# A graph and attention kernel in float32 parts: one staging place for each weight, and later weights prepared between the first gate operations

## The edit

Each weight has a staging place of its own: the three with two halves keep the three old ones, the seven others take the tiles that later hold the attention probabilities of one head each. No load waits for another weight; the order of issue is xT of batch 0, u3, xT of batch 1, x of both, adjT, w4, all biases as one load, w3, w5, u5, the mask, the rows of bv and bo, wq, wk, wv, wo. ScalarE and VectorE prepare u3, adjT and w4 ahead of the first gate step, and the rest between gate steps. The waits for x and xT are now separate, the mask is made after the first step of pair 0, and GpSimd no longer waits for the biases at its start.

```diff
-        SETUP = range(len(gated_weights))
+        SETUP = ("u3", "adjT", "w4")
-        AT_STEP = {1: range(len(gated_weights), len(all_weights) - 1),
-                   2: range(len(all_weights) - 1, len(all_weights))}
+        AFTER_SCALAR = {("a_hi", 0, 1): ("w3",), ("r_tanh", 0, 0): ("w5",), ("r_tanh", 0, 1): ("u5",),
+                        ("h_hi", 1, 1): ("wq", "wk", "wv"), ("cand", 2, 1): ("wo",)}
+        AFTER_VECTOR = {("a_lo", 0, 1): (("w3",), ("w5", "u5", "wq")), ("rh", 0, 0): (("w5",), ()),
+                        ("rh", 0, 1): (("u5",), ()), ("h_lo", 1, 1): (("wq", "wk", "wv"), ()),
+                        ("m", 2, 1): (("wo",), ())}
+        loaded = {name: sem("loaded_" + name) for _, name, _ in all_weights}
+        spare = iter(range(HEADS))
+        staged = {name: stage[("w4", "w3", "w5").index(name)] if chunks > C else probsT[:, next(spare)]
+                  for _, name, chunks in all_weights}
...
-            load_pair(0)
-            for n, (src, _, chunks) in enumerate(all_weights):
-                if n >= 3:
-                    sp.wait_ge(lo_ready, 4 if n == order_of["u5"] else n - 2)
-                sp.dma_start(stage[n % 3][:, 0:chunks, :],
-                             src.rearrange("(c p) n -> p c n", p=P)).then_inc(stage_loaded[n % 3], 16)
-                if n == 2:
-                    for m, bias in enumerate((w3b, w4b, w5b, u3b, u5b, bq, bk)):
-                        sp.dma_start(raw_bias[:, m, :], bias).then_inc(small_loaded, 16)
...
+            load_xT(0, 0)
+            load_weight("u3")
+            load_xT(0, 1)
+            load_x(0, 0)
+            load_x(0, 1)
+            for name in ("adjT", "w4"):
+                load_weight(name)
+            sp.dma_start(raw_bias[:], biases).then_inc(bias_loaded, 16)
+            for name in ("w3", "w5", "u5"):
+                load_weight(name)
+            sp.dma_start(mask[:], adj.rearrange("(c p) n -> p c n", p=P)).then_inc(mask_loaded, 16)
+            sp.dma_start(bv_rows[:], bv.partition_broadcast(P)).then_inc(rows_loaded, 16)
+            sp.dma_start(bo_rows[:], bo.partition_broadcast(P)).then_inc(rows_loaded, 16)
+            for name in ("wq", "wk", "wv", "wo"):
+                load_weight(name)
...
+            prepare(SETUP[0:1])
             for c in range(C):
                 split_xT(0, c)
             for n in range(C):
                 split_x(0, n)
-            prepare(SETUP)
+            prepare(SETUP[1:2])
+            sum_halves(("w4",))
+            prepare(SETUP[2:])
...
+            nc.vector.tensor_scalar(bias_z[:], bias_z[:], 0.5, None, ALU.mult).then_inc(bias_ready, 1)
+            sum_halves(("w3",))
...
+                    if first(pairs[lag]):
+                        split_now, sum_now = AFTER_VECTOR.get((name, a, b), ((), ()))
+                        prepare(split_now)
+                        sum_halves(sum_now)
+                        if (name, a, b) == ("h_new", 0, 1):
+                            make_mask()
```

More of the change, by code:

```diff
@@ L25 @@
 EPS = 1e-5
-SMALL = 10
 MASK = 1e9
@@ L132, in nth, with build @@
     return i * per_iteration + (k + 1)
-def build(nc, x, xT, adj, adjT, w3T, w3b, u3T, u3b, w4T, w4b, w5T, w5b, u5T, u5b,
-          wq, bq, wk, bk, wv, bv, wo, bo, out):
+def build(nc, x, xT, adj, adjT, w3T, u3T, w4T, w5T, u5T, wq, wk, wv, bv, wo, bo, biases, out):
     f32, f32r = mybir.dt.float32, mybir.dt.float32r
@@ L200, in build @@
         turn_bank, mix_bank = bank("turn_bank"), bank("mix_bank")
-        stage_loaded = [sem(f"stage_loaded{n}") for n in range(3)]
-        small_loaded = sem("small_loaded")
+        bias_loaded, rows_loaded, mask_loaded = sem("bias_loaded"), sem("rows_loaded"), sem("mask_loaded")
         hi_ready, lo_ready, sum_ready = sem("hi_ready"), sem("lo_ready"), sem("sum_ready")
-        pair_summed = sem("pair_summed")
+        pair_summed, mask_step, mask_made = sem("pair_summed"), sem("mask_step"), sem("mask_made")
         ident_zero, ident_ready = sem("ident_zero"), sem("ident_ready")
         bias_step, bias_ready = sem("bias_step"), sem("bias_ready")
-        x_loaded, x_kept = sem("x_loaded"), sem("x_kept")
+        x_loaded, xT_loaded, x_kept = sem("x_loaded"), sem("xT_loaded"), sem("x_kept")
         stored = [sem(f"stored{b}") for b in range(PAIR)]
@@ L303, in build, with half_of @@
         CHANGED = ("w4", "w3", "w5", "u5", "wq")
-        SETUP = range(len(gated_weights))
+        SETUP = ("u3", "adjT", "w4")
         SCALED = {"u5": 0.5, "wq": -SCORE_SCALE}
-        AT_STEP = {1: range(len(gated_weights), len(all_weights) - 1),
-                   2: range(len(all_weights) - 1, len(all_weights))}
+        AFTER_SCALAR = {("a_hi", 0, 1): ("w3",), ("r_tanh", 0, 0): ("w5",), ("r_tanh", 0, 1): ("u5",),
[7 more added lines that the diff above has]
+                  for _, name, chunks in all_weights}
+        def half_of(name, n):
+            return staged[name][:, n * C:(n + 1) * C, :].rearrange("p c n -> p (c n)")
         def first(i):
@@ L345, in _, with load_xT, load_x, load_weight @@
         def _(sp):
+            def load_xT(i, b):
+                sp.dma_start(xT_in[:, :, b * N:(b + 1) * N],
+                             xT[bass.ds(i * PAIR + b, 1)].rearrange("b (c p) n -> p (b c) n",
+                                                                    p=P)).then_inc(xT_loaded, 16)
+            def load_x(i, b):
+                sp.dma_start(x_in[:, :, b * D:(b + 1) * D],
+                             x[bass.ds(i * PAIR + b, 1)].rearrange("b (c p) d -> p (b c) d",
+                                                                   p=P)).then_inc(x_loaded, 16)
+            def load_weight(name):
+                src, _, chunks = all_weights[order_of[name]]
+                sp.dma_start(staged[name][:, 0:chunks, :],
+                             src.rearrange("(c p) n -> p c n", p=P)).then_inc(loaded[name], 16)
             def load_pair(i):
                 for b in range(PAIR):
[L348 to L352, removed]
+                    load_xT(i, b)
+                    load_x(i, b)
             def free_input(i):
@@ L361, in free_input @@
                 stand_alone(sp)
-            load_pair(0)
-            for n, (src, _, chunks) in enumerate(all_weights):
-                if n >= 3:
-                    sp.wait_ge(lo_ready, 4 if n == order_of["u5"] else n - 2)
-                sp.dma_start(stage[n % 3][:, 0:chunks, :],
-                             src.rearrange("(c p) n -> p c n", p=P)).then_inc(stage_loaded[n % 3], 16)
-                if n == 2:
-                    for m, bias in enumerate((w3b, w4b, w5b, u3b, u5b, bq, bk)):
-                        sp.dma_start(raw_bias[:, m, :], bias).then_inc(small_loaded, 16)
-                    sp.dma_start(bv_rows[:], bv.partition_broadcast(P)).then_inc(small_loaded, 16)
-                    sp.dma_start(bo_rows[:], bo.partition_broadcast(P)).then_inc(small_loaded, 16)
-                    sp.dma_start(mask[:], adj.rearrange("(c p) n -> p c n", p=P)).then_inc(small_loaded, 16)
+            load_xT(0, 0)
[13 more added lines that the diff above has]
+                load_weight(name)
             free_input(0)
@@ L652, in split_xT @@
             def split_xT(i, c):
-                act.wait_ge(x_loaded, nth(i, 2 * PAIR, 2 * PAIR - 1) * 16)
+                act.wait_ge(xT_loaded, nth(i, PAIR, PAIR - 1) * 16)
                 wait_ge(act, u_prod, nth(i, G, -1))
@@ L658, in split_x, with prepare @@
             def split_x(i, n):
-                act.wait_ge(x_loaded, nth(i, 2 * PAIR, 2 * PAIR - 1) * 16)
+                act.wait_ge(x_loaded, nth(i, PAIR, PAIR - 1) * 16)
                 wait_ge(act, a_prod, nth(i, G, -1))
                 copy(h_hi[:, n, :], x_in[:, n, :], h_hi_made)
-            def prepare(which):
-                for n in which:
-                    name = all_weights[n][1]
+            def prepare(names):
+                for name in names:
                     if name in CHANGED:
@@ L668, in prepare @@
                     else:
-                        act.wait_ge(stage_loaded[n % 3], 16 * (n // 3 + 1))
-                    copy(flat(w_s[name][0]), stage[n % 3][:, 0:C, :].rearrange("p c n -> p (c n)"), hi_ready)
+                        act.wait_ge(loaded[name], 16)
+                    copy(flat(w_s[name][0]), half_of(name, 0), hi_ready)
+            prepare(SETUP[0:1])
             for c in range(C):
@@ L675, in _ @@
                 split_x(0, n)
-            prepare(SETUP)
+            prepare(SETUP[1:])
             act.wait_ge(bias_ready, 1)
@@ L756, in body @@
                         (gated if name in GATED else attention)(name, a, b, pairs[lag])
-                    if first(pairs[lag]) and b == C - 1 and name == ("cand" if a == STEPS - 1 else "h_hi"):
-                        prepare(AT_STEP.get(a, ()))
+                    if first(pairs[lag]):
+                        prepare(AFTER_SCALAR.get((name, a, b), ()))
             iterations(act, body, SCALAR_ORDER, SCALAR_FINAL)
```

(63 more changed lines are left out.)

## The program it belongs to

```python
h = x
for _ in range(3):                                   # adj is used for both directions
    a = adj @ h;  av = concat([a, a])
    z = sigmoid(av @ w3.T + b3 + h @ u3.T + c3)
    r = sigmoid(av @ w4.T + b4 + h @ u3.T + c3)
    hv = tanh(av @ w5.T + b5 + (r * h) @ u5.T + c5)
    h = (1 - z) * h + z * hv
x = layernorm(x + h)
q, k, v = x @ Wq + bq, x @ Wk + bk, x @ Wv + bv      # 8 heads of 32
scores = q @ k.T / sqrt(32) + (1 - adj) * -1e9
x = layernorm(x + softmax(scores) @ v @ Wo + bo)
```

## Baseline

| | before |
|---|---|
| time, median of 3 (lowest to highest) | 1380.23 us (1379.83 to 1380.88) |
| profiled execution: its time, its span | 1381.32 us, 1379.5 us |
| TensorE matmul busy | 1335.2 us (97%) |
| VectorE, ScalarE, GpSimd busy | 910.2, 898.7, 410.5 us |
| first 45 us: TensorE matmul busy, granted clock | 24.91 us, 0.92 |
| chain that ended last: TensorE's share | 91% |

### Its profile

How to read it: one execution, slowest core, us unless ns; L and a number is a source line. 1 busy time by engine, 2 the same in 40 slices (tenths; PEclk the granted TensorE clock), 3 DMA queues, 4 the chain that set the end, 5 groups by cost and what they waited for, 6 DMA issues and landing times.

```text
span 1379.5 us, 28308 instructions
## 1 busy us (share of the span) xinstructions
PE 1335.2 (97%) x8832; PEld 1134.0 (82%) x8832; DVE 910.2 (66%) x2485; ACT 898.7 (65%) x2183; POOL 410.5 (30%) x390
## 2 busy tenths in 40 slices
PE   4879999999999999999999999999999999999987
PEld 3668888888888888888888888888888888888876
DVE  3445666667576676766667676666866666776678
ACT  3437757677675776757667675776767667775766
POOL 1324222422232234223322332233224322332221
PEclk9999999999999999999999999999999999999999
DMA  4012232121322212232121323212132221223200
GB/s 137 2 40 74 48 85 54 28 73 40 84 53 62 58 30 71 52 84 53 38 67 32 84 53 82 47 30 71 44 84 53 46 68 29 78 53 84 53 8 24
DMA packets 66850, 77.82 MB, mean 56 GB/s; under 512 B 14336, under 2 KB 43776, under 8 KB 66816
## 3 DMA queue, kind: packets, MB, share of 16 engines
q1 hardware_dynamic: 66816, 77.39, 21.9%
HBM read 21.77 MB, written 8.39 MB: 22 GB/s over the span
## 4 chain that ended last, share of the span: by engine, by line
PE 91%; DVE 1%; issue 1%; ACT 0%; POOLq 0%; POOL 0%; DVEq 0%; ACTq 0%
PE gate_bank L436 55%; PE turn_bank L589 8%; PE score_bank L436 6%; PE mix_bank L605 4%; PE score_bank L571 4%; PE turn_bank L436 3%; PE mix_bank L436 3%; PE gate_bank L506 3%; PE score_bank L524 1%; PE turn_bank L619 1%; PE gate_bank L575 0%; PE score_bank L575 0%; PE gate_bank L589 0%; DVE stage L924 0%; DVE hT L845 0%
## 5 line engine op out<-in xcount | busy, mean ns | idle before, releaser
L1006 POOL TENSOR_TENSOR rhT_lo<-rhT,rhT_hi 128x512 fp32r<-128x512 f32 x96 | 122.9, 1295 | 701.0 <-ACT rhT_hi L650 700.7
L734 ACT ACTIVATE stage<-stage,neg_max 128x256 f32<-128x256 f32 x496 | 246.4, 500 | 68.2 <-DVE neg_max L924 68.2
L436 PE MATMUL gate_bank<-aT_hi,w_hi 128*128 128x512 f32 x576 | 234.7, 408 | 10.1 <-ACT aT_hi L650 7.4
L924 DVE CUSTOM_DVE_ANT_0 stage<-score_bank,mask 128x256 f32<-128x256 f32 x496 | 189.0, 421 | 82.9 <-PE score_bank L571 53.3
L436 PE MATMUL gate_bank<-aT_hi,w_lo 128*128 128x512 f32 x576 | 228.8, 397 | 0.0
L436 PE MATMUL gate_bank<-aT_lo,w_hi 128*128 128x512 f32 x576 | 179.1, 397 | 0.0
L650 ACT ACTIVATE probsT<-turn_bank 128x512 f32<-128x512 f32 x248 | 147.4, 594 | 29.3 <-PE turn_bank L589 23.3
L589 PE MATMUL turn_bank<-ident,stage 128*128 128x128 f32 x992 | 156.5, 275 | 4.2 <-ACT probsT L650 4.2
L589 PEld LDWEIGHTS turn_bank<-ident,stage 128*128 128x128 f32 x992 | 118.0, 141 | 28.0 <-issue 9.2
L436 PEld LDWEIGHTS gate_bank<-aT_hi,w_hi 128*128 128x128 f32 x576 | 109.2, 190 | 33.8 <-ACT aT_hi L650 8.2
L838 DVE SCALAR_TENSOR_TENSOR move<-z_tanh,gate_bank 128x512 f32<-128x512 f32 x96 | 65.9, 687 | 106.0 <-ACT gate_bank L698 105.9
(11 more groups left out here) (194 smaller groups left out, 3216.0 us busy)
## 6 DMA issues: line engine op xcount, KB each, us to landing
k_stack<-kT_hi SPq DMA_DIRECT2D x240, 64.0 KB, 2.0
q_stack<-qT_hi SPq DMA_DIRECT2D x240, 64.0 KB, 2.0
xT_in<-xT SPq DMA_DIRECT2D x34, 256.0 KB, 3.5
x_in<-x SPq DMA_DIRECT2D x34, 256.0 KB, 3.7
out<-y SPq DMA_DIRECT2D x32, 256.0 KB, 2.3
k_stack<-kT_lo SPq DMA_DIRECT2D x120, 64.0 KB, 2.0
q_stack<-qT_lo SPq DMA_DIRECT2D x120, 64.0 KB, 2.0
stage<-w4T SPq DMA_DIRECT2D x1, 512.0 KB, 6.8
```

Source lines behind the costliest of these rows:

```text
L436: last = nc.tensor.matmul(psum, left_at(left[l], c), right_at(right[r], c), start=(start and n == 0), stop=(stop and n == wanted[-1]), ski ...
L734: nc.scalar.activation(L.probs[:, h % 2, n, :], L.neg_scores[:, h % 2, n, :], ACT.Exp, scale=-1.0, bias=neg_max[b][:, h, n:n + 1], accum_o ...
L924: nc.vector.tensor_tensor_reduce(out=L.neg_scores[:, h % 2, n, :], in0=L.score_bank[h % 2][:, n * N:(n + 1) * N], in1=mask[:, n, :], scale ...
L1006: nc.gpsimd.tensor_tensor(rhT_lo[:, c, :], rhT[:, c, :], rhT_hi[:, c, :].bitcast(f32), ALU.subtract).then_inc(rh_lo_made, 1)
```

## On the chip

New time over old: 0.9879, so faster.

| | before | after |
|---|---|---|
| time, median of 4 (lowest to highest) | 1380.08 us (1379.83 to 1380.88) | 1363.57 us (1362.71 to 1364.15) |
| ratio, 95% interval | | 0.9879 [0.9862, 0.9896] |
| profiled execution: its time, its span | 1381.32, 1379.5 us | 1362.71, 1360.9 us |
| TensorE matmul busy | 1335.2 us | 1329.7 us |
| first 45 us: matmul busy, granted clock | 24.91 us, 0.92 | 34.87 us, 1.00 |

The account below looks back on a forecast made before the run. TensorE's late start and its wait for aT_hi were taken to set the time: 4.4 + 6.7 = 11.1 us, plus up to 1.8 for clock, minus 1 to 2 for new waits, net 11; 1369.2 us expected, range 1366.2 to 1373.0.

Parts of the forecast that it names:

- a shift of the start reaches the end nearly whole: Whole trace: everything after the start follows TensorE, so a shift of the start should reach the end whole.
- Start of TensorE, forecast 4.4 us earlier at 7.2 us: Program start: ScalarE needs three loads instead of four before hT_hi, 5.8 us instead of 7.68; TensorE starts 4.4 us earlier.
- The 6.73 us wait for aT_hi vanishes, r starts near 15.3 us: Ahead of the first r products: aT_hi is ready at about 14.5 us, so TensorE's 6.73 us wait goes.
- Up to 1.8 us if the clock stays granted through r: First dozen r products: 2.8 us at the later pace instead of 4.64, a possible extra gain of up to 1.8 us.
- Minus 1 to 2 us for new waits from preparation between the gate steps: First gate steps: VectorE's work ahead of rh and splits of w5, u5 just ahead of v, w cost 1 to 2 us.
- wq late as the way to no gain: VectorE before rh: at 137 GB/s wq would land near 30 us, rh would start as before, time about 1381 us.
- Nothing after the first step changes in amount: Everything after the first step: claimed to keep its amount, so no gain or loss was counted there.
- The deduction: First gate steps: about 1 to 2 us taken off the gain for new waits from preparation between them.
- the caution on the clock: First r products: the gain of up to 1.8 us was made conditional on the clock staying granted through r.

## Afterwards

### Why the prediction was too small

The main cause of the gain is TensorE's earlier and unbroken start: with three weights prepared ahead of the first gate step instead of six, and loads that wait for no other weight, the z products of the first step begin 13.06 us earlier in the two traces. A second cause, which the prediction did not have, is worth about 4.5 us: the second pair's inputs no longer wait in the DMA queue's program behind the load of wo. Together, less 0.4 us that the moved mask costs, that is 17.2 us by the traces; 16.5 were measured (1380.08 to 1363.57 us), 11 forecast. That a shift of the start reaches the end nearly whole, as forecast, held: TensorE led by 18.73 us at 83 us, 1.56 of it from one more fall of the clock that of the two only the trace of before has, and by 18.6 at the end.

- **Start of TensorE, forecast 4.4 us earlier at 7.2 us:** right; 4.06, at 7.53.
- **The 6.73 us wait for aT_hi vanishes, r starts near 15.3 us:** right; 0.19 us of wait, 15.05 us. The early loads alone do not do it: with them, but w3, w5 and u5 still prepared ahead of the first gate step, r started at 21.04 us after a wait of 5.20, and the kernel took 1371.2 us. So deferring the preparation is worth 7.65 us of the 16.5 on top of the early loads; the deferral without a place for each weight was not run.
- **Up to 1.8 us if the clock stays granted through r:** came almost whole; the dozen r products took 2.97 us, not 4.64 (1.67 us saved). They had run at a granted clock of 0.58 after the 6.73 us of standing still, and run at 1.00 after a wait of 0.19 us.
  The Trainium skill, "TensorE: Matmul & The Clock Gate", Part 1, says that the low clock is the default and activity releases it; this trace agrees, 0.58 against 1.00 in that stretch.
- **Minus 1 to 2 us for new waits from preparation between the gate steps:** mis-sized. TensorE's only new wait there was 0.33 us, for aT_lo, and the moved mask cost 0.4 us in the second step. VectorE came to the split of w5 at 18.39 us and of u5 at 19.60, well ahead of v near 20.8 us, because the last load that it stood before, wq, was there and scaled by 17.88 us. The deduction and the caution on the clock made the forecast about 2 us too small for the start.
- **wq late as the way to no gain:** it did not happen; from 4.5 to 12.6 us the loads ran at 294 to 371 GB/s, not at 137. The 137 was read where the loads were of another kind: from 9 to 13.5 us of the trace of before 847 of the 1371 packets are under 512 B, and the seven bias loads of 1 KB each, which the change makes one, were landing.
- **Nothing after the first step changes in amount:** this is the step that failed. In the third step of pair 0 TensorE had waited 2.69 us for r_tanh (ScalarE's tanh of the r gate) and then worked at a lower clock (0.61 and 0.70 in two slices of 2.5 us); without the wait the stretch from the end of the second step to the next pair's u products is 4.5 us shorter (17.75 for 22.27 us). r_tanh stood behind the split of pair 1's inputs on ScalarE; those inputs were issued at 68.03 us, behind wo, whose load waited for a shared place to come free. With a place for each weight they are issued at 29.08 us. The row of that wait was in the profile before; the forecast read the waits only up to r.

That the second cause is real was tried both ways. In the changed kernel, with the loads of wo and of the second pair held until wv was split, the wait for r_tanh came back (1.44 us) and the kernel took 1368.5 us, 4.9 more; but about 1.5 of the 4.8 us in its trace come from a fall of the clock ahead of the held loads, so this run shows the wait and not its price. In the kernel before, with only wo moved behind those inputs, or only wo given a place of its own, the wait was gone, the stretch of 22.27 us took 17.76 and 17.80 us, and TensorE stood 4.0 to 5.4 us ahead at 97 us. The medians of those two (1381.2 and 1382.2 us) hide it: in 13 of their 22 timed runs, and in the second trace of the first, the end is about 7 us later. In the two traces of such runs TensorE worked at the lower clock for some 13 us in the last stage; at the same mean granted clock the first of them was about 4 us under the kernel before (medians: 3.6 us at 0.994, 4.1 at 0.986). Why they met that stretch more often than the kernel before is open, and so is whether the changed kernel ever meets it: its four runs, at a mean granted clock of 0.995 and 0.996, did not.

### What to carry to other kernels

When a load's wait is taken out of a queue's program, look at what stands behind it in that program, not only at the data it brings: here the inputs of the next pair were the hidden cost. Before summing, follow every wait of the bounding engine through the whole profile back to what made it, and see whether the touched queue or buffers stand there. And put preparation that only later steps need where the engines that do it have slack: here w3, w5 and u5 cost TensorE 0.33 us between the gate steps, and 7.65 us ahead of the first one, a restart at the lower clock included.

### What the runs showed of the hardware

- One queue with its loads issued back to back moved 294 to 371 GB/s in every slice of 0.45 us from 4.5 to 12.6 us, 343 on average, where the queue before had slices of 1.1 us at 88 to 146 (from 9 to 13.5 us, with 847 of 1371 packets under 512 B). The Trainium skill, "DMA: Bandwidth & Descriptors", Specifications, gives about 358 GB/s as the limit of HBM for a core; the average of 343 lies under it, but eight slices of the first 18 us stand at 362 to 387, so as a hard limit this trace does not show it.
- The granted clock can fall with TensorE busy throughout: in the last stage one execution of the kernel before with wo issued behind the next pair's inputs had 0.73 over 25 us of which TensorE was busy all 25 by its records, another of the same kernel 1.00. The two spans, 1381.3 and 1373.9 us, differ by 7.4 us, of which 0.6 arose ahead of 98 us; that is more than moving the load was worth (4.5 us).
